# Reading the query and key rows back group by group instead of batch by batch, in an attention block between two expert layers

### What is the reference?

```
x = x + 0.5 * ffn(layernorm(x))     # first expert layer
x = x + attention(layernorm(x))
x = x + 0.5 * ffn(layernorm(x))     # second expert layer

ffn(x):  probs = softmax(x @ router);  the two largest of 8 kept
         sum_e combine_e * silu(x @ w1[e]) @ w2[e]
         + sigmoid(x @ shared_gate_w) * (silu(gate) * up) @ shared_down
attention(x):  q, k, v = x @ Wq.T, x @ Wk.T, x @ Wv.T   in 16 heads of 8
         scores = q @ k.T / sqrt(8) - slope_h * (key - query), causal
         softmax(scores) @ v, heads joined, @ Wo.T
```

### Which lines change?

The read of a batch is cut into its four groups: `read_rows(G)` reads two of the eight pairs of heads, with four transfers of 96 KB. Each group has a semaphore of its own for each of the two tiles (`rows_ready`), and TensorE waits for it in slot 0 of every group. Only the four groups of batch 0 are read before the periods. From then on period n reads group n + 4, behind `maximum_rows(n + 1)`, in periods 0 to 11. For groups 8 and later the read waits for the transposed scores of group G - 8 alone. The values' projection stays where it was; its table only gets another name.

```diff
-        qa_ready, ka_ready = [sem("qa_ready0"), sem("qa_ready1")], [sem("ka_ready0"), sem("ka_ready1")]
+        rows_ready = [[sem(f"rows_ready{i}_{g}") for g in range(NG)] for i in range(2)]
...
-        XT_AT, READ_AT = {0: 2, 5: 3}, {4: 2, 8: 3}
+        XT_AT, VALUES_AT = {0: 2, 5: 3}, {4: 2, 8: 3}
...
-            def read_rows(b):
-
+            def read_rows(G):
+
+                b, g = divmod(G, NG)
                 if b >= 2:
-                    sp.wait_ge(t_ready, NU * NG * (b - 1))
-                for i, (scr, to, ready) in enumerate(((scr_q, QA, qa_ready), (scr_k, KA, ka_ready))):
+                    sp.wait_ge(t_ready, NU * (G - 2 * NG + 1))
+                pairs = slice(GH // 2 * g, GH // 2 * (g + 1))
+                for i, (scr, to) in enumerate(((scr_q, QA), (scr_k, KA))):
                     sp.wait_ge(scr, 48 * (b + 1))
                     rows = scratch[i, b].rearrange("(pair par d) s n -> par d s pair n", par=2, d=HD)
                     for par in range(2):
-                        sp.dma_start(to[b % 2][64 * par:64 * par + PROD, :, :],
-                                     rows[par].rearrange("d s pair n -> (d s) pair n")).then_inc(ready[b % 2], 16)
+                        sp.dma_start(to[b % 2][64 * par:64 * par + PROD, pairs, :],
+                                     rows[par][:, :, pairs, :].rearrange("d s pair n -> (d s) pair n")).then_inc(rows_ready[b % 2][g], 16)
...
             for b in range(2):
                 write_parts(b, 0)
                 write_parts(b, 1)
-                read_rows(b)
+                if b == 0:
+                    for G in range(NG):
+                        read_rows(G)
             maximum_rows(0)
             for n in STEPS:
                 if 0 <= n + 1 < NGT:
                     maximum_rows(n + 1)
-                if n in READ_AT:
-                    read_rows(READ_AT[n])
+                if n + NG < NGT:
+                    read_rows(n + NG)
...
-                if i == 0 and g == 0:
-                    pe.wait_ge(qa_ready[b % 2], 32 * (b // 2 + 1))
-                    pe.wait_ge(ka_ready[b % 2], 32 * (b // 2 + 1))
+                if i == 0:
+                    pe.wait_ge(rows_ready[b % 2][g], 64 * (b // 2 + 1))
```

More of the change, by code:

```diff
@@ L534, in _ @@
                                 middle_qk(b, k)
-                    if n in READ_AT and i == 9:
-                        values(READ_AT[n])
+                    if n in VALUES_AT and i == 9:
+                        values(VALUES_AT[n])
                     if (b := batch_done(n)) is not None and i == 9:
```

### What did one profiled run look like?

One profiled execution on the slowest core, in us unless ns is written; L12 is line 12 of the kernel. 1 busy time (PEld: TensorE's weight loads), 2 busy tenths in 40 slices (PEclk: granted clock), 3 DMA queues, 4 the chain that ended last, 5 costly groups with the idle time before them and its releaser, 6 DMA issues.

```text
span 331.5 us, 7083 instructions
## 1 busy us (share of the span) xinstructions
PE 287.5 (87%) x2328; PEld 186.1 (56%) x2328; DVE 253.2 (76%) x1061; ACT 171.6 (52%) x326; POOL 124.5 (38%) x253
## 2 busy tenths in 40 slices
PE   0498998989982899999899995998999999999995
PEld 0487887977650534334343343332344698889894
DVE  4559798788995488898788983899822397987865
ACT  2143332432350478877688874778688532424330
POOL 0466245306151044447414533384733342430300
PEclk9999999999996559999999998999899999999999
DMA  6810000690269002114702293000000000100010
GB/s 182 211 24 0 2 0 5 209 168 5 68 175 141 0 2 91 65 43 86 113 2 98 98 147 48 1 4 4 1 3 1 2 2 0 34 1 32 3 32 32
DMA packets 19899, 17.71 MB, mean 53 GB/s; under 512 B 1692, under 2 KB 18652, under 8 KB 19804
## 3 DMA queue, kind: packets, MB, share of 16 engines
q1 hardware_dynamic: 19144, 17.04, 23.3%
q10 hardware_dynamic: 720, 0.23, 0.3%
HBM read 9.74 MB, written 7.34 MB: 52 GB/s over the span
## 4 chain that ended last, share of the span: by engine, by line
PE 53%; DVE 16%; DMA 8%; POOL 7%; issue 6%; ACT 5%; SPq 4%; DVEq 0%; ACTq 0%; POOLq 0%
PE bank L837 13%; PE bank L968 8%; PE bank L936 7%; PE bank L775 6%; DMA QA<-smaxT 5%; DVE X L634 5%; PE bank L776 5%; PE bank L777 5%; DVE masked_s L702 3%; POOL probs L369 2%; ACT probs L479 2%; DVE stats L571 2%; DMA X<-in_x 2%; SPq L254 2%; PE bank L991 2%
## 5 line engine op out<-in xcount | busy, mean ns | idle before, releaser
L702 DVE CUSTOM_DVE_ANT_0 masked_s<-bank,causal_sb 128x512 f32<-128x512 f32 (+3 forms) x256 | 109.7, 485 | 23.9 <-PE bank L909 23.9
L479 ACT ACTIVATE probs<-bank 128x512 f32<-128x512 f32 x160 | 89.6, 602 | 39.5 <-PE bank L936 38.9
L634 DVE SCALAR_TENSOR_TENSOR X<-bank,coef,X 128x128 f32<-128x128 f32 x288 | 80.7, 342 | 21.0 <-PE bank L837 14.6
L837 PEld LDWEIGHTS bank<-w_sb,act 128*128 128x128 f32 x512 | 67.7, 193 | 5.9
L369 POOL TENSOR_SCALAR_AFFINE_SELECT probs<-probs 128x512 f32<-128x512 f32 x64 | 39.8, 636 | 79.5 <-ACT probs L479 79.5
L936 PE MATMUL bank<-QA,KA 57*128 57x128 bf16 (+3 forms) x256 | 59.3, 318 | 10.1 <-DMA QA<-smaxT 9.8
L837 PE MATMUL bank<-w_sb,act 128*128 128x128 f32 x512 | 67.9, 276 | 0.0
L909 PE MATMUL bank<-KA,QA 54*128 54x512 bf16 (+3 forms) x256 | 59.6, 320 | 6.9 <-DVE smax L702 6.0
L418 ACT ACTIVATE act<-bank 128x512 f32<-128x512 f32 x72 | 41.8, 594 | 40.1 <-PE bank L777 40.1
L968 PE MATMUL bank<-probs,VA 128*32 128x256 f32 (+2 forms) x640 | 53.4, 402 | 1.4 <-issue 0.9
L775 PE MATMUL bank<-XH,w_hi 128*128 128x512 f32 x88 | 42.8, 486 | 4.9 <-DVE gated L619 2.3
(11 more groups left out here) (83 smaller groups left out, 322.5 us busy)
## 6 DMA issues: line engine op xcount, KB each, us to landing
qk_scratch<-qk_parts SPq DMA_DIRECT2D x8, 384.0 KB, 2.6
QA<-qk_scratch SPq DMA_DIRECT2D x8, 384.0 KB, 6.1
KA<-qk_scratch SPq DMA_DIRECT2D x8, 384.0 KB, 9.5
qk_scratch<-qk_parts SPq DMA_DIRECT2D x8, 256.0 KB, 2.9
qk_scratch<-qk_parts SPq DMA_DIRECT2D x8, 128.0 KB, 2.8
QA<-smaxT SPq DMA_DIRECT2D x64, 3.0 KB
out_x<-X SPq DMA_DIRECT2D x4, 256.0 KB, 2.3
X<-in_x SPq DMA_DIRECT2D x3, 256.0 KB, 6.1
```

Of the source, the lines that this page charges most:

```text
L479: nc.scalar.activation(dst, src, ACT.Exp).then_inc(exp_done, 1)
L634: m = nc.vector.scalar_tensor_tensor(X[:, b * NT + t, :], Y_BANK[i % 3][:, t * P:(t + 1) * P], coef[:, j % 2, t, n:n + 1], X[:, b * NT + t ...
L702: r = nc.vector.tensor_tensor_reduce(masked_s[:, u % 4, off:off + n], bank[:, off:off + n], causal_sb[:, S - n:S], 1.0, -3e38, ALU.add, AL ...
L837: m = nc.tensor.matmul(Y_BANK[i % 3][:, r], a, w2_sb[:, n, :], start=True, stop=True)
```

### What were the times without the change?

| what | us |
|---|---|
| median of the 3 runs | 333.55 |
| lowest and highest run | 333.43, 335.55 |
| time of the profiled execution | 334.14 |
| its span, from the first to the last instruction | 331.5 |
| TensorE busy in the span | 287.5 (87%) |
| VectorE busy | 253.2 (76%) |
| ScalarE busy | 171.6 (52%) |
| GpSimd busy | 124.5 (38%) |

### What was expected?

TensorE, busy 87% of the span, bounds the kernel, idling longest for the maximum's rows queued behind reads. -5.9 - 0.1 - 3.9 - 0.5 + 0.5 = -9.9 us from the profiled 334.14 gives 324.2, median 323.7 us; range 321.2 to 327.8.

### Did it help?

The kernel now needs 3.5% less time.

The changed kernel takes 323.7 us in the median of 4 runs (321.76 to 326.77), against 334.55 us for the kernel before beside it (333.43 to 336.40). The ratio is 0.9651, with a 95% interval of 0.9569 to 0.9734. Ratios with their intervals compare the runs that lie within 1.5% of the fastest of their kernel, medians and ranges take all runs, so the two need not divide out. The profiled execution takes 322.91 us, with a span of 320.8; the forecast was a time of 323.7 and a span of 321.6. Lines above 115 or so have moved by three or four in the changed kernel: line 936 is now 939, 909 is 912, 254 is 256, 991 is 994.

What follows compares the result with a forecast made beforehand.

Steps and rivals of the forecast that it cites:

- The first stall: TensorE idle 5.90 us ahead of group 0's transposed scores, the maximum's rows waiting behind batch 1's read; forecast -5.9 us.
- the rival of VectorE: Stalls overlap work VectorE owes anyway: the first worth at most 3 us, the third at most 1; no chance given.
- The second: Group 6's rows land late behind a read, but TensorE is busy until almost then; forecast -0.1 us.
- The third: TensorE idle 3.93 us ahead of group 10's transposed scores, waiting for rows behind a read; forecast -3.9 us.
- The clock: Half-speed matmuls after the third stall, in period 10: between 0 and 1.2 us comes back, forecast -0.5 us.
- the first spell: Low clock from 102 to 103 us until 122 to 123: the change leaves its fall and slow work alone; forecast 0.
- Rival A: After the first stall's removal the clock comes back sooner in periods 0 and 1: 2 us, 321.7; chance 0.13.
- What it adds: 48 more issues, hidden by SyncE, and reads right behind the rows of groups 1 to 12; forecast +0.5 us.
- rival B: Reads slow the rows by about half a microsecond, costing 2.5 us in place of 0.5: 325.7; chance 0.15.
- C: Only one stall goes, since VectorE or GpSimd's split takes the third stall's place: 327.6 us; chance 0.07.
- Rival D: Slower: rows of all groups 1 to 12 land late behind their reads; gain gone at 1.8 us delay; chance 0.03.
- d: Delay of the rows' landing by reads issued right behind them, groups 1 to 12; taken as 0.1 us, below 1.4.

Runs made afterwards that it cites:

- the first two experiments: Against the kernel before: group reads for batch 1 only, 329.46 us, ratio 0.9897; group reads for batches 2 and 3 only, 330.83 us, ratio 0.9926.

### Why was the prediction right, point by point?

- **The first stall** was forecast at 5.9 us and gave 5.67. In two later executions of the changed kernel group 0 starts at 102.57 and 102.76 in place of 103.31, so some 0.7 us of this is spread. Then 0.7 us was lost in period 0 (10.72 us, against 10.04), and so in both later ones (10.67 and 10.72). The forecast held VectorE to be idle behind the stall. It was idle only once the early maxima were done (103.9), and now the first scores of period 0 come while it still works on them: from the first transposed score to line 775 (now 779) it is 2.04 us where it was 1.40. This is the smaller part of what the rival of VectorE, in the first two experiments, had foreseen. Period 1 gave 0.24 back.
- **The second**, 0.1 us, gave 0.07 from group 5 to group 9. The chain alone would have promised 2.5 there.
- **The third** was forecast at 3.9 us and gave 4.00. The experiments add what the trace of before could not tell: its length differs from execution to execution (2.3 us idle in one, 3.9 in another), and the rate of the read accounts for less than half of that.
- **The clock** was the mis-sized term. Forecast 0.5 for period 10, it gave 1.31, the whole of the 1.2 us that the working had as its upper end. For the first spell "the fall stays and the slow work is the same, only earlier" held in this execution: 13.3 us at 1.2 GHz from the first transposed score on, against 13.7. It is no constant, since two more executions of the changed kernel have 12.7 and 16.1. Rival A did not come true in this place: with the stall gone, the clock did not come back sooner. Nor did the rule of the Trainium skill's page "TensorE: Matmul & The Clock Gate", section "The HAM clock gate", of a quick return; the short spells, of 3.4 us, do follow it.
- **What it adds** was forecast at 0.5 us for the rows that share the queue with reads behind them. It measured 0 (1.8 us to landing for group 11, before and after), so rival B, a delay of half a microsecond, did not come true either, nor C, another wait in the place of the third stall (period 9 takes 7.65 us, where it took 11.65). Both errors, 0.5 too much cost and 0.8 too little gain, go the same way. Less the 0.4 lost by group 4 and the 0.2 that the first stall fell short, they make most of the 0.8 us by which the gain in the spans, 10.7, exceeds the forecast 9.9.
- Two terms that no step had: a spell of low clock in period 4 (-1.47) and one missing in period 13 (+1.53). They cancelled in the profiled execution. They need not: in a later profiled execution of the changed kernel, 326.31 us, there are four spells, in its best profile (322.02) two. The price of 1.5 us each, read from the periods, fits much of the spread of 5 us between runs. That the median is 323.7 to the tenth is luck: the runs spread over 5 us, and a gain of nearly 1 us more than forecast met a kernel before whose median was 1.0 us higher than on record (334.55, against 333.55).
- **Chances.** Rival D, slower, had the gain gone with a delay of 1.8 us in all periods. The kernel with the reads ahead of the rows makes just this delay, and its gain is gone (ratio 1.0055). So the price was about right; but the delay there comes from SyncE's issues, and none from the transfers themselves was seen. D's price at d = 2.1 was mis-added: with a slack of 1.4 the other seven groups lose 0.7 each, not 0.5, which makes 15.4 in place of 14, and 338.6 us. Nothing else used it.

### What carries over to other kernels?

A short transfer that somebody waits for should not be queued behind a long one that nobody needs yet: here it landed 3.7 to 7.8 us after its issue in place of 1.8. Moving one long read alone gave 4 to 5 us of the 11, and cutting the reads so that each piece is through before the next urgent transfer gave the rest. Whether another place for the undivided reads of batches 2 and 3 would have given it too was not tried; a whole read takes 9 to 10 us, as long as a period. Put the cut pieces behind the urgent issues, since a piece ahead costs its issue time on the issuing engine even where it costs nothing in the queue. In the chain of waits, book only the idle time of the engine at the end of a late transfer, not the transfer's excess: 2.5 us of excess at group 6 were worth 0.1.

### What was not expected of the hardware?

- A period with the same instructions takes 8.94 or 10.47 us (period 13), and 9.85 or 11.32 (period 4), by whether the clock falls in it; in period 13 the gap of TensorE ahead (1.34 of 2 us busy) is the same in both.
- The spells of low clock in all these profiles last 3.4, 6.8, 10.2, 13.7, 17.1 or 20.5 us, and nothing between. The kernel before has 27.3 us of them in its profiled execution, the changed one 17.1.
- The long spell, with 13 to 16 us of work at 1.2 GHz in the changed kernel, goes away when small gaps (0.3 to 1.3 us each, from 99 to 103, and some around 106) are filled with wide matmuls; with only the first ones filled, the clock fell at 106.6 and stayed low for 10.2 us in one execution, and fell at 112.1 for 3.4 us in another.
- The same 1.5 MB read ran at 163 and 175 GB/s over 8 us in two executions, and the wait behind it differed by 1.6 us, more than the rate explains.
- Four reads of 96 KB ahead of the rows left their landing at 1.70 to 1.72 us after the last issue in seven of the eight landings that the chain shows.
- Why the clock falls behind the same gap in one execution and not in another stays open.
